# Two expert layers: from every expert for every token to tokens sorted by expert

### Which function is being tuned?

```python
# layer 0: top 2 of 8
scores = jax.nn.softmax(logits, axis=-1)
k_scores, k_ids = jax.lax.top_k(scores, K)
k_w = k_scores / (k_scores.sum(axis=-1, keepdims=True) + eps)
combine = jnp.sum(jax.nn.one_hot(k_ids, E, dtype=x.dtype) * k_w[..., None], axis=1)
g = jnp.einsum('td,efd->etf', xt, Wg)
u = jnp.einsum('td,efd->etf', xt, Wu)
h = jax.nn.relu(g) * u
out_e = jnp.einsum('etf,edf->etd', h, Wd)
out = jnp.einsum('te,etd->td', combine, out_e)
...
# layer 2: top 1 of 8
assign = jnp.argmax(aff, axis=1)
...
    h = _layernorm(xs, ln_g[e], ln_b[e])
    h = jax.nn.relu(h @ w1[e].T + b1[e])
    ye = xs + h @ w2[e].T + b2[e]
    y = y + jnp.where((es == e)[:, None], ye, 0.0)
out_sorted = alpha * y + (1.0 - alpha) * xs
```

### What does the change do?

Both expert stages are rewritten. A token's row (128 features, its index and its routing weight, 520 bytes) is sent by an indirect DMA of GpSimd to a slot in DRAM; slots are sorted by expert and each expert's slots are padded to full tiles of 128. There are `tiles_of(2)` = 39 tiles in layer 0 and `tiles_of(1)` = 23 in layer 2, filled or not. The expert stage loads one tile at a time, turns it on TensorE, multiplies it with the weights of the one expert that the tile belongs to (the expert's number is read into a register of the engine), turns the hidden values, multiplies down, weighs, and writes the 128 rows back to DRAM by an indirect DMA. A new stage then reads the rows in token order, and TensorE turns and sums them. Routing also computes the slot of each choice and the expert of each tile, and now runs ahead of the mixer of its layer; the scatter's DMAs are issued by GpSimd during the mixer's stages. Layer 2's expert weights stay in SBUF through its attention, whose `masked_row` has 2 buffers in place of 4. The slots are first filled from a constant array with rows of zeros. Core of the diff (the old bodies of the functions stand above):

```diff
+def tiles_of(choices):
+    return (choices * T + EXPERTS * (P - 1)) // P
+class Dispatch:
+    def __init__(self, s, slots, results, choices):
+        self.slots, self.results, self.choices = slots, results, choices
+        self.tiles = slots.shape[0] // P
+        self.rows = s.sb("rows", [P, NT, choices, ROWW])
+        self.slot = s.sb("slot", [P, NT, choices], I32)
+        self.expert = s.sb("expert", [1, 2, self.tiles], I32)
+        self.cleared, self.scattered, self.returned = s.sem("cleared"), s.sem("scattered"), s.sem("returned")
+    def clear(self, queue, blank):
+        queue.dma_start(self.slots, blank).then_inc(self.cleared, 16)
+    def scatter(self, nc, pool, n0, n1):
+        if n0 == 0:
+            pool.wait_ge(self.cleared, 16)
+        for n in range(n0, n1):
+            for k in range(self.choices):
+                nc.gpsimd.indirect_dma_start(
+                    out=self.slots, out_offset=bass.IndirectOffsetOnAxis(ap=self.slot[:, n, k:k + 1], axis=0),
+                    in_=self.rows[:, n, k, :], in_offset=None).then_inc(self.scattered, 16)
...
+            def turn(j):
+                if j >= 2:
+                    pe.wait_ge(copied, (j - 1) * K)
+                for t in range(TC):
+                    last = nc.tensor.transpose(tr[:, j % 2, t * P:(t + 1) * P],
+                                               feat[:, (j * TC + t) * P:(j * TC + t + 1) * P], ident)
+                last.then_inc(turned, 1)
+            turn(0)
+            turn(1)
+            pe.wait_ge(made, 1)
+            pe.wait_ge(chosen, 1)
+            nc.tensor.matmul(cnt[:, 0, :, :], before, c[:, :, :], start=True, stop=True)
+            nc.tensor.matmul(cnt[:, 1, :, :], ones[:, :], c[:, :, :], start=True, stop=True).then_inc(counted, 1)
+            turn(2)
+            turn(3)
...
+            dve.wait_ge(counted, 1)
+            step(nc.vector.tensor_copy(tot[:, :, :], cnt[:, 1, :, :].rearrange("p n e -> p e n")))
+            step(nc.vector.tensor_tensor_scan(inc[:, :, :].rearrange("p e n -> p (e n)"), resets,
+                                              tot[:, :, :].rearrange("p e n -> p (e n)"), 0.0, ALU.mult, ALU.add))
+            n_e = inc[:, :, NT - 1:NT]
+            step(nc.vector.tensor_tensor(over[:, :, :], n_e.to_broadcast([P, EXPERTS, NT]),
+                                         steps16.unsqueeze(1).to_broadcast([P, EXPERTS, NT]), ALU.is_gt))
+            step(nc.vector.tensor_reduce(tl[:, :], over[:, :, :], AX.X, ALU.add))
+            step(nc.vector.tensor_tensor_scan(cum[:, :], ones[:, 0:EXPERTS], tl[:, :], 0.0, ALU.mult, ALU.add))
+            step(nc.vector.tensor_tensor(tl[:, :], cum[:, :], tl[:, :], ALU.subtract))
+            step(nc.vector.tensor_tensor(tot[:, :, :], inc[:, :, :], tot[:, :, :], ALU.subtract))
+            step(nc.vector.scalar_tensor_tensor(inc[:, :, :], tl[:, :].unsqueeze(2).to_broadcast([P, EXPERTS, NT]), float(P),
+                                                tot[:, :, :], ALU.mult, ALU.add))
+            step(nc.vector.tensor_tensor(a[:, :, :], inc[:, :, :].rearrange("p e n -> p n e"), cnt[:, 0, :, :], ALU.add))
+            for k, onehot in enumerate(onehots):
+                step(nc.vector.tensor_tensor(b[:, :, :], a[:, :, :], onehot[:, :, :], ALU.mult))
+                step(nc.vector.tensor_reduce(at[:, :, :], b[:, :, :], AX.X, ALU.add))
+                step(nc.vector.tensor_copy(D.slot[:, :, k:k + 1], at[:, :, :]))
+            step(nc.vector.tensor_tensor(le[:, :, :], cum[:, :].unsqueeze(1).to_broadcast([P, TN, EXPERTS]),
+                                         tile_no[:, 0:TN].unsqueeze(2).to_broadcast([P, TN, EXPERTS]), ALU.is_le))
+            step(nc.vector.tensor_reduce(ex[:, :, :], le[:, :, :], AX.X, ALU.add))
+            step(nc.vector.tensor_scalar(ex[:, :, :], ex[:, :, :], float(EXPERTS - 1), None, ALU.min))
+            step(nc.vector.tensor_copy(D.expert[:, 0, :], ex[0:1, :, 0]))
+            nc.vector.tensor_scalar(D.expert[:, 1, :], ex[0:1, :, 0], float(DFF), None, ALU.mult)
...
+def experts_stage(nc, name, D, ident, w_up, w_down, w_gate=None, b1=None, b2=None, ln_g=None, ln_b=None, weights_in=()):
+    glu = w_gate is not None
+    TN = D.tiles
+    GIN = 6
+    with Stage(nc, name) as s:
+        px, pu = s.ps("x", [P, P]), s.ps("up", [P, 2, DFF])
+        pg = s.ps("gate", [P, 2, DFF]) if glu else None
+        ph, po = s.ps("hidT", [P, FC, P]), s.ps("out", [P, 2, CH])
+        gin, xT = s.sb("gin", [P, GIN, ROWW]), s.sb("xT", [P, 2, P])
+        relu = s.sb("relu", [P, 2, DFF]) if glu else None
+        hid, hT, y = s.sb("hid", [P, 2, DFF]), s.sb("hT", [P, 2, FC, P]), s.sb("y", [P, 4, P])
+        biased = None if glu else s.sb("biased", [P, 2, P])
...
+            sp.wait_ge(D.scattered, 16 * NT * D.choices)
+            for i in range(TN):
+                if i >= GIN:
+                    sp.wait_ge(y_out[(i - GIN) % 4], ((i - GIN) // 4 + 1) * 16)
+                sp.dma_start(gin[:, i % GIN, :], D.slots[i * P:(i + 1) * P, :]).then_inc(gin_in[i % GIN], 16)
+        @block.tensor
+        def _(pe):
+            def expert(i):
+                return nc.tensor.value_load(D.expert[0:1, 1, i:i + 1], min_val=0, max_val=(EXPERTS - 1) * DFF)
+            def turn_x(i):
+                pe.wait_ge(gin_in[i % GIN], (i // GIN + 1) * 16)
+                if i:
+                    pe.wait_ge(x_taken, i)
+                nc.tensor.transpose(px[:, :], gin[:, i % GIN, 0:P], ident).then_inc(x_turned, 1)
+            def up_tile(i, e):
+                pe.wait_ge(x_taken, i + 1)
+                if i >= 2:
+                    pe.wait_ge(hid_done, i - 1)
+                if glu:
+                    nc.tensor.matmul(pg[:, i % 2, :], xT[:, i % 2, :], w_gate[:, bass.ds(e, DFF)], start=True, stop=True)
+                nc.tensor.matmul(pu[:, i % 2, :], xT[:, i % 2, :], w_up[:, bass.ds(e, DFF)], start=True,
+                                 stop=True).then_inc(up_done, 1)
+            def turn_hid(i):
+                pe.wait_ge(hid_done, i + 1)
+                if i:
+                    pe.wait_ge(hid_taken, i)
+                for c in range(FC):
+                    last = nc.tensor.transpose(ph[:, c, :], hid[:, i % 2, c * P:(c + 1) * P], ident)
+                last.then_inc(hid_turned, 1)
+            def down_tile(i, e):
+                pe.wait_ge(hid_taken, i + 1)
+                if i >= 2:
+                    pe.wait_ge(y_done if glu else biased_done, i - 1)
+                for c in range(FC):
+                    last = nc.tensor.matmul(po[:, i % 2, 0:P], hT[:, i % 2, c, :], w_down[:, bass.ds(e + c * P, P)],
+                                            start=c == 0, stop=c == FC - 1)
+                last.then_inc(down_done, 1)
+            for sem, count in weights_in:
+                pe.wait_ge(sem, count)
+            turn_x(0)
+            e = [expert(0)]
+            up_tile(0, e[0])
+            turn_x(1)
+            for i in range(TN + 1):
+                if i + 1 < TN:
+                    e.append(expert(i + 1))
+                    up_tile(i + 1, e[i + 1])
+                if i < TN:
+                    turn_hid(i)
+                if i:
+                    down_tile(i - 1, e[i - 1])
+                if i + 2 < TN:
+                    turn_x(i + 2)
+        @block.scalar
+        def _(act):
+            def take_x(i):
+                act.wait_ge(x_turned, i + 1)
+                if i >= 2:
+                    act.wait_ge(up_done, i - 1)
+                nc.scalar.activation(xT[:, i % 2, :], px[:, :], ACT.Copy).then_inc(x_taken, 1)
+            def rectify(i):
+                if glu:
+                    act.wait_ge(up_done, i + 1)
+                    if i >= 2:
+                        act.wait_ge(hid_done, i - 1)
+                    nc.scalar.activation(relu[:, i % 2, :], pg[:, i % 2, :], ACT.Relu).then_inc(relu_done, 1)
+                else:
+                    act.wait_ge(hid_turned, i + 1)
+                    if i >= 2:
+                        act.wait_ge(down_done, i - 1)
+                    e = nc.scalar.value_load(D.expert[0:1, 0, i:i + 1], min_val=0, max_val=EXPERTS - 1)
+                    for c in range(FC):
+                        ins = nc.scalar.activation(hT[:, i % 2, c, :], ph[:, c, :], ACT.Relu,
+                                                   bias=b1[:, bass.ds(e * FC + c, 1)])
+                    ins.then_inc(hid_taken, 1)
+            def weigh(i):
+                act.wait_ge(down_done if glu else biased_done, i + 1)
+                act.wait_ge(gin_in[i % GIN], (i // GIN + 1) * 16)
+                if i >= 4:
+                    act.wait_ge(y_out[i % 4], i // 4 * 16)
+                src = po[:, i % 2, 0:P] if glu else biased[:, i % 2, :]
+                nc.scalar.activation(y[:, i % 4, :], src, ACT.Copy, scale=gin[:, i % GIN, P + 1:P + 2]).then_inc(y_done, 1)
+            for i in range(TN + 1):
+                if glu:
+                    if i == 0:
```

(186 more changed lines are left out.)

194 lines of the change are left out of this document (69 added, 125 removed).

### What does the profiler show before the change?

How to read it: one execution, slowest core, us unless ns; L and a number is a source line. 1 busy time by engine, 2 the same in 40 slices (tenths; PEclk the granted TensorE clock), 3 DMA queues, 4 the chain that set the end, 5 groups by cost and what they waited for, 6 DMA issues and landing times. The chain is left out here.

```text
span 2127.9 us, 33710 instructions
## 1 busy us (share of the span) xinstructions
PE 1796.1 (84%) x12659; PEld 906.2 (43%) x12659; DVE 1222.3 (57%) x2376; ACT 860.9 (40%) x1466; POOL 330.2 (16%) x770
## 2 busy tenths in 40 slices
PE   6799999966877887769998687999379999599996
PEld 3344444422333334435554433444245555255554
DVE  3433333347998995467885411112747887288883
ACT  2122222245222212336776132333127777167773
POOL 0011111110000000033222011121014223033231
PEclk8799999977998997779999689999669999799998
DMA  5250000000000000113111353000023111121111
GB/s 180 39 119 1 0 0 0 1 0 0 0 0 0 0 0 0 50 55 98 64 61 48 107 110 41 0 0 0 9 73 102 62 62 54 55 68 65 61 64 56
DMA packets 85109, 91.09 MB, mean 43 GB/s; under 512 B 10410, under 2 KB 64044, under 8 KB 84052
## 3 DMA queue, kind: packets, MB, share of 16 engines
q1 hardware_dynamic: 84948, 88.94, 14.6%
HBM read 64.61 MB, written 23.72 MB: 42 GB/s over the span
## 5 line engine op out<-in xcount | busy, mean ns | idle before, releaser
L1103 ACT ACTIVATE att_prob<-att_scoresT 128x512 f32<-128x512 f32 x864 | 474.5, 596 | 228.1 <-PE att_scoresT L1046 214.0
L1137 DVE CUSTOM_DVE_ANT_0 att_masked_row<-att_wide,mask 128x640 bf16<-128x640 f32 (+3 forms) x384 | 392.7, 1023 | 90.8 <-PE att_wide L1029 90.2
L1046 PE MATMUL att_scoresT<-a_qs,a_ks 128*128 128x128 bf16 (+3 forms) x1824 | 330.5, 270 | 19.1 <-DMA a_qs<-att_rows_m 11.8
L392 PE MATMUL moe_down<-moe_hid,m_moe_down 128*128 128x512 f32 x512 | 261.8, 598 | 0.0
L1061 PE MATMUL att_out<-att_prob,att_vh 128*9 128x128 f32 x6912 | 225.4, 274 | 2.9 <-ACT att_prob L1103 2.9
L1137 DVE CUSTOM_DVE_ANT_0 att_masked_row<-att_narrow,mask 128x128 bf16<-128x128 f32 (+3 forms) x384 | 187.2, 487 | 66.7 <-PE att_narrow L1029 66.7
L445 DVE TENSOR_TENSOR moe_hid<-moe_relu,moe_up 128x512 f32<-128x512 f32 x128 | 87.9, 687 | 224.4 <-ACT moe_relu L413 224.4
L1029 PE MATMUL att_wide<-a_ks,a_qs 125*128 125x512 bf16 (+3 forms) x768 | 208.8, 354 | 0.0
L1046 PEld LDWEIGHTS att_scoresT<-a_qs,a_ks 128*128 128x128 bf16 x1824 | 135.8, 98 | 155.1 <-ACT att_prob L1103 47.8
L1061 PEld LDWEIGHTS att_out<-att_prob,att_vh 128*9 128x9 f32 x6912 | 169.9, 90 | 33.6 <-issue 20.3
L458 POOL TENSOR_TENSOR x<-x,moe_wout 128x512 f32<-128x512 f32 x64 | 83.9, 1311 | 644.8 <-DVE moe_wout L427 373.1
(11 more groups left out here) (279 smaller groups left out, 1968.3 us busy)
## 6 DMA issues: line engine op xcount, KB each, us to landing
moe_comb<-comb SPq DMA_DIRECT2D x16, 1024.0 KB, 25.0
a_qs<-q_parts SPq DMA_DIRECT2D x96, 144.0 KB
a_ks<-k_parts SPq DMA_DIRECT2D x96, 144.0 KB
ctx<-att_ctx SPq DMA_DIRECT2D x96, 128.0 KB, 4.2
k_parts<-a_k_parts SPq DMA_DIRECT2D x20, 256.0 KB, 3.7
q_parts<-a_q_parts SPq DMA_DIRECT2D x18, 256.0 KB, 3.2
m_moe_up<-in_moe_up SPq DMA_DIRECT2D x2, 2048.0 KB, 10.0
m_moe_down<-in_moe_down SPq DMA_DIRECT2D x2, 2048.0 KB, 14.5
```

Of the source, the lines that this page charges most:

```text
L392: ins = nc.tensor.matmul(down[:, e % 2, :], w_down[:, k * P:(k + 1) * P], hid[:, k % (2 + LAG), :], start=c == 0, stop=c == FC - 1)
L1046: last = nc.tensor.matmul(st[:, n % 2, t * P:(t + q1 - q0) * P], ks[u % BUFS][:, kt * P:(kt + 1) * P], qs[u % BUFS][:, q0 * P:q1 * P], sta ...
L1103: nc.scalar.activation(prob[:, n % SLOTS, :], st[:, n % 2, :], ACT.Exp).then_inc(exp_done, 1)
L1137: nc.vector.tensor_tensor_reduce(masked_row[:, n % ROWS, 0:(qt + 1) * P], ps[:, 0:(qt + 1) * P], mask[:, SEQ - (qt + 1) * P:SEQ], -1.0, FL ...
```

### How long did it take before?

| what | value |
|---|---|
| time, median of 3 runs | 2132.04 us (2122.45 to 2135.63) |
| the profiled execution | 2129.67 us, its span 2127.9 us |
| PE busy | 1796.1 us (84%) |
| PEld busy | 906.2 us (43%) |
| DVE busy | 1222.3 us (57%) |
| ACT busy | 860.9 us (40%) |
| POOL busy | 330.2 us (16%) |
| granted TensorE clock, mean | 0.909 |
| from 84 to 488 us: PE busy, granted clock | 382.01 of 404 us, 0.96 |
| from 1390 to 1700 us: PE busy, granted clock | 253.93 of 310 us, 0.86 |

### Did it help?

Change in run time: -13.3%.

The changed kernel took 1847.04 us (median of 4 runs, 1845.34 to 1850.6) against 2132.93 us of the kernel before, measured beside it (2122.45 to 2135.63). The ratio is 0.867, 95% interval 0.8638 to 0.8702. The profiled execution took 1850.6 us, its span was 1848.8 us.

What follows compares the result with a forecast made beforehand. Both expert stages were taken as bound by TensorE. From 2132 us, 231 saved on experts, plus 10 for routing and 6 for scatters, gave 1917, stated as 1915 us, with 8 chances in 10 for 1840 to 2000.

Steps and rivals of the forecast that it cites:

- The old stage of layer 2: Layer 2's expert stage before the change: 256 matmuls, about 220 us at TensorE's steady pace, 226 with waits.
- The forecast for layer 0's old stage: Layer 0's expert stage before the change: 384 matmuls at 0.86 us pace, 330 us.
- A tile's price: New expert stages: 4.8 us for a tile of layer 0, 3.9 for layer 2; 187 and 90 us in all.
- A turn of 128x128: New expert tile on TensorE: five turns, estimated at 0.2 us each.
- reading the expert's number and for hops: New expert tile: reading the expert's number and semaphore hops, estimated at 1.0 us more for each tile.
- The eight passes of down: New expert tile: down as four 128-column matmuls, eight short passes bound by weight loads, 1.05 us.
- Gate and up: New expert tile: one up matmul, in layer 0 a gate too, of 0.86 us each.
- The fixed part: New expert stages: filling the pipe, last write back, reading and summing rows, 28 us in layer 0 and 20 in layer 2.
- The routing: Routing: some 20 more small DVE steps a layer, 14 us in all, less about 4 for the DRAM round trip.
- The scatters: GpSimd's scatters: hide behind retention and attention at about 1.5 us an issue; 6 us allowed for what shows.
- The masked rows: Attention: two buffers of masked rows should cost nothing, since one engine writes them in order.
- The strongest way to the other side: Rival: GpSimd needs 6 us or more per 128-row indirect DMA, giving about 2170 us; slower by over 1%: 0.03.

### Why was the prediction right in direction and range, and what it missed?

The forecast was 1915 us (1840 to 2000) with faster at 0.95; the kernel took 1847.04. The forecast saved 217 us, the measurement 286.

**The main cause.** The change is faster because 39 and 23 tiles replace 128 tile-sized units of work in each layer (8 experts x 16 groups of 128 tokens). A tile in the new form is dearer than its share in the old one: computing every tile twice cost 4.28 us for each added tile in layer 0 and 3.37 in layer 2, where the old form spent 335.6 / 128 = 2.62 and 260.5 / 128 = 2.04 us. At these prices 128 tiles would take about 550 and 430 us, as an estimate, longer than before. The count alone wins: the two expert stages fell from 335.6 to 191.7 and from 260.5 to 101.5 us. That the old stage of layer 0 was paced by TensorE shows in the kernel before, where it was busy 300.0 us from 100 to 400 us, and with half of the units left out, where the stage took 204.0 us.

**The old stage of layer 2 was mis-sized.** The forecast put it at 226 us, 220 for the pace of its matmuls and 6 for waits; it took 260.5. With one broadcast of the routing weights in place of eight, the old stage lost 24.6 us, while layer 0's stayed at 335.1 against 335.6. So the step that took the pace of TensorE in a steady stretch for the whole stage failed: in the first chunk each expert waited for its broadcast, 72.5 us of waits on DVE in all. TensorE's own idle time ahead of this layer's up matmuls was 26.4 us in the kernel before, in a row that the forecast had at hand when it allowed 6. Of the other 10 us, 2.6 are an addition at the head of the stretch that the forecast did not count, and 4 are waits for an expert's input that stayed with one broadcast (10.3 us where 6 were allowed). The rest is open; the granted clock was 0.80 in the stage's first 40 us and 1.00 from 1350 us on, and no run isolates it. The forecast for layer 0's old stage, 330 us, was 5.6 short.

**A tile's price was mis-sized.** The forecast was 4.8 and 3.9 us; the timeline shows 4.15 and 3.26. With the ends of the stages, the two new expert stages took 293.2 us where 325 were forecast, 32 less. In layer 0 three terms came out lower and one higher. A turn of 128x128 was taken as 0.2 us, so five as 1.0; four in a row took 0.46 us, 0.12 each, and the fifth 0.27. For reading the expert's number and for hops 1.0 us was allowed, and the visible wait is 0.45; with the numbers fixed when the program was built, layer 0's tile kept 4.15 us and layer 2's fell by 0.19. The eight passes of down took 0.89 us where 1.05 were forecast. Gate and up took 2.08 where 1.72 were forecast. What a tile waits for is the copy of its own turned input, 0.45 us in layer 0 and 0.70 in layer 2, since that turn stands right ahead of the tile's first matmul. In layer 0 the way from there over ACT and DVE to the turn of the hidden values takes 2.80 us with or without the reads, so the reads do not set the pace there.

**The fixed part was right.** Filling the pipe, last write back and join were put at 28 and 20 us; from the run with doubled tiles they are 25 and 24. It is not all fixed: GpSimd's drain ahead of the barrier grows by 0.08 us with each write back.

**The routing was right in sum, in part by luck.** 20 small DVE steps a layer, 14 us, less 4 for the trip through DRAM were forecast. The routing stages grew by 6.8 and 3.9 us, 10.7 in all. In layer 0 the steps cost 6.2 us and the trip saved 2.6, near the 7 and 2 of the forecast; the other 3.3 are the router's matmuls, which took 6.97 us in place of 3.71 in a stage whose granted clock was 0.50 against 0.66 before. In layer 2 the norm beside the routing came out 2.5 us shorter at a higher granted clock (1.00 against 0.79), so that stretch shows only +1.4.

**The scatters do not hide.** The forecast allowed 6 us for what shows, at 1.5 us for an issue. Each cost 1.26 us, less than allowed, yet 32 of them are 40.3 us of GpSimd beside a retention part of 38.1 us. They are also dealt in three lots with a barrier behind each, and the last 10 take 12.5 us, with 1.8 of drain behind them, beside an output stage of 7.2. The part took 55.0 us, and with the scatters in a stage of their own 38.4. Some 4 of these 17 us stand in a norm that ran at a lower granted clock (0.62 against 0.80) and did not wait for the scatters. In layer 2 the first stage of attention, which the 16 scatters stand beside, took 28.6 us with them, 20.9 with the scatters in a stage of their own and 21.6 before. So some 17 us in layer 0 and 7 to 8 in layer 2 in place of 6: the step compared the issue with the whole mixer, not with each stage between barriers.

**The copy that fills the slots was left out of the forecast.** It stretched the first stage from 31.6 to 39.3 us. Issued after the weights, it cost nothing there (31.9 us). The totals cannot show it: the program then took 1839.08 us, but 0.8666 of the kernel before run beside it, where the changed kernel took 0.867.

**The masked rows** of attention, with two buffers in place of four, were put at no cost. Layer 3 has two attentions with them and took 644.6 us in place of 652.5, and between 647.4 and 651.8 in the four other profiled runs that have them, so no cost is seen; no run changed this alone.

**The strongest way to the other side**, GpSimd at 6 us or more for an indirect DMA, fell: 0.96 us and 0.30 us until the next.

In one sum, against the 215 us that the terms of the forecast saved: old stages larger than thought (40), new ones cheaper (32), untouched stages shorter in the traced execution (12), the other stages of layer 2's attention shorter (4) and routing with its norm (2) come to 90 us more. Scatters (18) and the first stage (8) take 26 us off, and 279 us is what the two spans differ by.

### What carries over to other kernels?

Computing only the chosen experts pays by the ratio of units of work, so price one unit of each form first: here a sorted tile costs 1.6 times its share in the dense form, and would break even, as worked out from these runs, at some 70 tiles of 128 (335.6 us less 25 fixed, over 4.28, is 73 in layer 0; 70 in layer 2). Work that is to hide behind other stages must fit between each pair of barriers, not in their sum. Large filling copies belong behind the loads that a barrier waits for. And GpSimd's indirect DMAs are paid a second time at the barrier, in its drain.

### What did the runs show of the hardware?

GpSimd issued an indirect DMA of 128 rows in 0.96 us, with 0.30 us to the next, whether it scattered 520-byte rows or 512-byte ones; it landed 2.2 to 2.4 us after issue (median). At the end of an expert stage its drain grew by 0.08 us with each write back: 1.93, 3.23, 3.80 and 6.41 us behind 23, 39, 46 and 78. Behind 10, 16 and 32 scatters in a row it ended 1.8, 2.1 and 2.7 us after the last one. But some issues of the changed kernel took longer (its timeline, POOL and then DVE):

```profile
63.51 0.96 POOL L293 DMA_INDIRECT slots<-m_rows,m_slot  x1 [0.30 <-issue]
64.77 2.65 POOL L293 DMA_INDIRECT slots<-m_rows,m_slot  x1 [0.30 <-issue]
67.72 1.88 POOL L293 DMA_INDIRECT slots<-m_rows,m_slot  x1 [0.30 <-issue]
69.91 0.96 POOL L293 DMA_INDIRECT slots<-m_rows,m_slot  x1 [0.30 <-issue]
```

```profile
64.36 4.47 DVE L231 TENSOR_TENSOR_SCAN b<-w_decay,a 128x1024 f32<-128x1024 f32 x2 [4.62 <-ACT a L221]
```

The two long ones, 2.65 and 1.88 us, lie beside DVE's scans from 64.36 to 68.8 us, and with the scatters in stages of their own none of the 48 took over 1.17 us. The Trainium skill, page "GPSIMD Engine Reference", section "8. Key points", says that GpSimd shares its SBUF interfaces with VectorE and contends with VectorE's instructions that have two SBUF inputs; the trace agrees here in place and time, though no run took the scan away.

Untouched norms vary from one execution to the next with the granted clock, and by more than some parts of the change. The norm for layer 2's experts took 13.7 us in the profiled execution of the changed kernel and 20.6 in that of the run with fixed expert numbers (windows: us, busy time of the engines, granted clock, DMA share, GB/s; the changed kernel, then that run):

```profile
768.00:781.00 13.00, 11.45 (x48) 6.36 (x48) 8.30 (x16) 3.24 (x8) 0.00 (x0) 1.00 0.89 319
```

```profile
768.00:788.00 20.00, 18.52 (x48) 10.38 (x48) 8.88 (x16) 3.24 (x8) 0.00 (x0) 0.59 0.82 312
```

The same 48 passes have a granted clock of 1.00 in the one, which is the level of 2.4 GHz, and 0.59 in the other, mostly the level of 1.2 GHz. With the norm ahead of it, it took 29.1 us in three of the five profiled executions of the new form and 40.6 in the other two. Layer 3 spread from 644.6 to 654.0 us over eight profiled executions with the same code in it, but for the buffers of the masked rows. A difference of 10 us in such a program is read from its stage, not from the total.
